# Audio tower on one core: VectorE's order of work in steps one and two of a unit, keys and values ahead of row numbers

## The edit

In VectorE's list of a unit `dve_kv` is called behind the mask of step 1, ahead of `dve_best16(v, 0)`, where it stood behind the mask of step 2; `dve_row_numbers` is called behind the mask of step 2, where it stood behind that of step 1. The instructions are the same, and so are all waits.

```diff
                     if p == 0:
                         lay.dve_candidates(v)
                     if p == 1:
+                        lay.dve_kv(v, k, other)
                         lay.dve_best16(v, 0)
+                    if p == 2:
                         lay.dve_row_numbers(v, (u + 1) % GROUPS == 0)
-                    if p == 2:
-                        lay.dve_kv(v, k, other)
                     if p == 3:
                         lay.dve_best16(v, 1)
                         lay.dve_places(v, 0)
```

## The computation

```python
def _pk(x, Wq_pk, pk_keys):
    b, n, _ = x.shape
    q = (x @ Wq_pk).reshape(b, n, P, HEADS, DIM_KEY).transpose(2, 0, 1, 3, 4)
    sim = jnp.einsum('pbnhd,pkhd->pbnhk', q, pk_keys)
    scores, idx = jax.lax.top_k(sim, PK_TOPK)          # 16 of 64 keys, in both halves
    ...
    final_scores, pk_idx = jax.lax.top_k(score, FINAL_TOPK)   # 16 of 256 sums
    final_indices = jnp.take_along_axis(index, pk_idx, axis=-1)
    final_scores = jax.nn.softmax(final_scores, axis=-1)
    return (final_scores, final_indices)
...
k = jnp.einsum('bnhk,bnhkd->bnhd', kv_scores, keys_table[ind])
v = jnp.einsum('bnhk,bnhkd->bnhd', kv_scores, values_table[ind])
sim = jnp.einsum('bihd,bjhd->bhij', q, k)
sim = jnp.where(causal, sim, neg)
attn = jax.nn.softmax(sim, axis=-1)
out = jnp.einsum('bhij,bjhd->bhid', attn, v)
out = out.transpose(0, 2, 1, 3).reshape(b, n, HEADS * DIM)
return out @ Wo
```

## Where the time went without the edit

| | us |
|---|---|
| time, median of 3 runs (4241.04 to 4243.45) | 4241.4 |
| time of the profiled execution | 4239.36 |
| its span in the profile | 4237.6 |
| TensorE busy | 3598.5 (85%) |
| VectorE busy | 3240.3 (76%) |
| ScalarE busy | 2207.6 (52%) |
| GpSimd busy | 1418.1 (33%) |
| 39 us around the middle of a turn (3121 to 3160): TensorE, VectorE, ScalarE, GpSimd busy | 35.42, 34.57, 25.69, 23.00 |

### Its profile

One profiled execution on the slowest core, in us unless ns is written; L12 is line 12 of the kernel. 1 busy time (PEld: TensorE's weight loads), 2 busy tenths in 40 slices (PEclk: granted clock), 3 DMA queues, 4 the chain that ended last, 5 costly groups with the idle time before them and its releaser, 6 DMA issues. The chain is left out here.

```text
span 4237.6 us, 58175 instructions
## 1 busy us (share of the span) xinstructions
PE 3598.5 (85%) x17882; PEld 2210.5 (52%) x17882; DVE 3240.3 (76%) x10431; ACT 2207.6 (52%) x4733; POOL 1418.1 (33%) x1565
## 2 busy tenths in 40 slices
PE   3688979797979898599898798899799888798896
PEld 2455555555555555355555455555455555455554
DVE  5475756666666766588988789888788898789886
ACT  3334343434343342366666566666566666666664
POOL 0000000000000000266555455556456556465654
PEclk9888879797979899699999899999899999999998
DMA  4000000000000000111111111111011111111112
GB/s 121 7 1 8 1 7 1 7 1 7 1 8 1 8 1 7 38 55 32 33 51 32 30 52 32 34 55 34 25 55 34 53 33 34 50 34 32 54 32 39
DMA packets 56666, 120.35 MB, mean 28 GB/s; under 512 B 27520, under 2 KB 35968, under 8 KB 53888
## 3 DMA queue, kind: packets, MB, share of 16 engines
q0 software_dynamic: 33280, 68.22, 6.4%
q1 hardware_dynamic: 22896, 46.15, 3.6%
q10 hardware_dynamic: 144, 1.82, 0.1%
HBM read 115.06 MB, written 1.05 MB: 27 GB/s over the span
## 5 line engine op out<-in xcount | busy, mean ns | idle before, releaser
L1652 PE MATMUL ps<-wts,table 128*128 128x384 f32 x4096 | 1542.7, 501 | 0.0
L1726 ACT ACTIVATE exps<-ps,shift 128x768 f32<-128x768 f32 x1024 | 920.7, 900 | 816.6 <-PE ps L1638 751.0
L1770 DVE SCALAR_TENSOR_TENSOR wts<-ps,exps 128x768 f32<-128x768 f32 x1024 | 979.0, 956 | 278.3 <-ACT exps L1726 67.1
L1881 POOL DMA_INDIRECT gathered<-table_rows_dram,rows x1040 | 991.8, 954 | 333.7 <-issue 319.8
L1652 PEld LDWEIGHTS ps<-wts,table 128*128 128x128 f32 x4096 | 775.3, 196 | 358.2 <-issue 32.1
L1638 PE MATMUL ps<-mixes,sel 128*128 128x384 f16 x2048 | 522.1, 338 | 223.9 <-DVE wts L1770 148.4
L2423 POOL IOTA order<- 128x54 int32 x1 | 0.2, 168 | 1727.4 <-PEq L2407 1727.4
L1906 POOL TENSOR_TENSOR gathered<-gathered 128x1024 f32<-128x1024 f32 (+2 forms) x192 | 278.7, 1452 | 686.2 <-DVE row_weights L1869 676.2
L1090 PE MATMUL ps<-path,tree_w 128*128 128x512 f16 x2040 | 485.6, 389 | 1.6 <-ACT path L1216 1.1
L1638 PEld LDWEIGHTS ps<-mixes,sel 128*128 128x128 f16 x2048 | 169.9, 102 | 494.9 <-DVE wts L1770 294.1
L1892 ACT ACTIVATE gathered<-gathered,row_weights 128x128 f32<-128x128 f32 x1024 | 362.5, 394 | 69.6 <-DMA gathered<-table_rows_dram,rows 68.0
(11 more groups left out here) (301 smaller groups left out, 5622.4 us busy)
## 6 DMA issues: line engine op xcount, KB each, us to landing
table<-table_dram SPq DMA_DIRECT2D x9, 2048.0 KB
gathered<-table_rows_dram,rows POOLq DMA_INDIRECT x1040, 2.5
front<-head_dram SPq DMA_DIRECT2D x66, 128.0 KB, 2.1
path<-tree_w_dram SPq DMA_DIRECT2D x16, 512.0 KB, 8.6
room<-win_dram SPq DMA_DIRECT2D x9, 640.0 KB, 3.8
path<-wide_dram SPq DMA_DIRECT2D x1, 1920.0 KB, 12.3
packed<-pack_dram ACTq DMA_DIRECT2D x1, 1774.0 KB, 12.5
wo<-head_dram SPq DMA_DIRECT2D x64, 16.0 KB
```

The source lines that it names most:

```text
L1652: pe.matmul(m.ps[:, 4 + u % 2, 0:NDENSE], m.table[:, table, c * 128:(c + 1) * 128], m.wts[:, (u * CHUNKS + c) % RING, :], start=c == 0, st ...
L1726: a.activation(m.exps[:, at, :], m.ps[:, at, 0:NDENSE], ACT.Exp, bias=m.shift[:, 0:1]).then_inc(s["exp"], 1)
L1770: v.scalar_tensor_tensor(m.wts[:, at, :], m.ps[:, sums, 0:NDENSE], 0.0, m.exps[:, sums, :], ALU.is_ge, ALU.mult).then_inc(s["weights"], 1)
L1881: pool.indirect_dma_start(m.gathered[:, place, r, :], None, m.dram["table_rows"], bass.IndirectOffsetOnAxis(m.rows[:, r:r + 1], 0)).then_i ...
```

## A guess before measuring

In the last layer neither engine alone sets the pace: TensorE and VectorE wait for each other in turn. VectorE's 0.6 us a unit over 64 units is 38 us: 4241.4 - 38 = 4203 us, 4188 to 4224 in 8 cases of 10.

## On the chip

The edit saved 1.2% of the run time.

The changed kernel takes 4196.7 us (median of 4 runs, 4193.9 to 4198.8) against 4242.4 us (4 runs, 4241.0 to 4256.5): a ratio of 0.9884, 95% interval 0.9862 to 0.9907, that is 46 us less.

The account below looks back on a forecast made before the run.

Parts of the forecast that it names:

- 0.6 us for a unit: Last layer, mask of step 4: VectorE free for it near 3126.8 instead of 3127.45 us, 0.6 us a unit.
- the 1.19 us that TensorE waits: TensorE's step 3 wait for multiplied keys and values should vanish; counted whole, 72 us would go.
- TensorE is held again at mask 9: TensorE waits 1.99 us for the mask of step 9, so the unit gains only what VectorE gains.
- the mask of step 3 come some 0.1 us later: VectorE, row numbers (0.93 us) and multiplication (0.68) exchanged: mask of step 3 starts some 0.1 us later than before.
- 64 units times 0.6 us is 38 us: Last layer: VectorE's gain of 0.6 us in each of 64 units, 38 us off 4241.4, giving 4203 us.
- The way to a slower kernel: Multiplication waits 0.8 us at step 1 for the previous unit's last products: about 4254 us; slower by over 0.2%: 0.04.

## Looking back

### Why the prediction was right, and the two terms that it lacked

**What made the kernel faster.** VectorE's multiplication of keys and values came too late for TensorE, which waited 1.19 us for it in nearly every unit, and handed the delay on to ScalarE and back to VectorE, which idled 0.76 us before mask 4. With the multiplication one mask earlier both waits are gone (88.0 to 15.9 us and 47.0 to 1.9 us in all) and the stretch from mask 1 to mask 4 takes 5.92 us instead of 6.61. A kernel in which the multiplication alone was moved took 4199.8 us, where the whole change takes 4196.7 and the kernel before some 4240; one in which the row numbers alone were moved took 4255.5.

**The gain of a unit is VectorE's, not TensorE's.** The prediction took 0.6 us for a unit, VectorE's share, and not the 1.19 us that TensorE waits, as TensorE is held again at mask 9. That was right, and the size was nearly so: 0.69 us in the traces, and again 0.69 us a unit with useless matmuls in TensorE's wait for mask 9 and half of the gathers left out (which makes the fourth sequence's output wrong and leaves the other work as it was). The prediction let the mask of step 3 come some 0.1 us later, which it does not (3.86 us behind mask 1 before, 3.85 after).

**64 units times 0.6 us is 38 us.** The sum came out near the 46 us measured, inside the range of 4188 to 4224 us. But that it came so near is in part luck. The prediction took everything behind mask 4 to be shifted as it stood, and put nothing down for two things there that changed, one by some 16 us and the other by some 19, in opposite directions. It also counted 64 units where the first of each of the four turns gains nothing.

- Late rows took back 0.27 us a unit from mask 4 to 9. GpSimd issues 16 gathers at 1.25 us each. They begin at a fixed place of the unit before, 7.3 to 7.5 us behind its mask 9, so what shortens the unit shortens their time. ScalarE waits for them 142.8 us instead of 68.0. In the changed kernel with useless matmuls in TensorE's wait for mask 9, the stretch took 14.27 us with all gathers and 13.77 with half of them left out.
- TensorE's clock gave 0.3 us a unit. Behind its wait of 2 us for mask 9 the granted clock fell in 43 of 64 units before and in 32 after, in one trace of each, and a unit in which it falls is 1.7 us longer. The Trainium skill (TensorE: Matmul & The Clock Gate, the section "What's actually happening") has this as a gate that passes half of the pulses when the array has lately been little busy; the trace agrees as to the two levels. That idle time brings the fall about was shown: with ten useless matmuls in that idle time it fell there in no unit, and the kernel before took 4181.0 instead of 4239.4 us.

**The two are linked.** A unit with the low clock gives the gathers 1.7 us more: in the changed kernel mask 4 to 9 takes 13.9 us in a unit that follows such a one, and 14.3 in the others. With the useless matmuls in both kernels the change is worth only some 11 us (4181.0 to 4170.0), and ScalarE's wait for rows is 147.2 and 214.2 us; around TensorE's waits for the queries, which such rows hold up, the clock fell in two units of the one and four of the other. With the useless matmuls and half of the gathers gone the change is worth 37 us (4129.3 to 4091.9), the forecast 38. Of what the change brought, some 23 us are the order's, after the gathers took their part (60 units times 0.39 us, the difference of units of the same clock), and some 19 us come from 11 units fewer with the low clock: 42 us, where the two traced executions differ by 41 and the medians by 46.

**The way to a slower kernel.** The prediction feared that the multiplication would wait at step 1 for the last products of the unit before. It doesn't: in the unit shown those products ended at 3095.34 us, the mask of step 1 started at 3095.77, and the multiplication at 3096.64, with no idle time between, and the trace shows VectorE idle ahead of it only once, at the start of a block.

**What stays open.** Why the clock fell in 32 units and not in 43. In the changed kernel TensorE idles 2.0 us at the same place, and of two neighbouring units with 2.00 and 1.99 us of it one kept its clock and the other didn't. The kernel with the multiplication alone moved has 33 such units, that with the row numbers alone moved 50. It is not chance unit by unit: in both traces the sequence of low and undisturbed units is the same in the first two turns. But the number seems to differ from one execution to the next as well. Of the 17 executions of the kernel before that list a clock beside the experiments, the fastest took 4225 us with a mean granted clock of 0.912, the slowest 4249 us with 0.906. Each count is from one trace, and no run here shows what sets it; so how much of the 19 us another execution would show is open.

### What to carry to other kernels

When engines with fixed orders wait for each other in turn, follow a saved wait around the ring: what was gained here is the smallest saving on it (0.69 us, of the 1.19 that TensorE no longer waits), up to the place where an engine is held again by something else. Then ask what runs beside the ring at a pace of its own; gathers issued one by one (here 20 us in a unit of 36) took back a part of the gain when the ring got shorter. And price a TensorE wait with the clock that follows it: here 2 us of idle time cost another 1.7 us in two units of three, and filling it with useless matmuls was worth 58 us in the kernel before, more than the change itself.

### What the runs showed of the hardware that was not expected

- Behind a wait of TensorE of 2.0 us, in units of which it is busy some nine tenths, the clock fell to its lower level in 43 of 64 units: four products of 128x384 in f32 then took 2.77 us instead of 1.45. Behind the same wait in the other units it stayed, and in one unit of the changed kernel (at 3925 us) it stayed behind a wait of 2.5 us for the queries.
- Ten matmuls of 128x384 in f16, whose result nobody reads, kept the granted clock at 1.00 from mask 9 to mask 12 in all 64 units of both kernels.
- A gather of 128 rows took GpSimd 0.95 us on average, with 0.30 us to the next; 16 of them are 20 us. The Trainium skill (DMA: Bandwidth & Descriptors, the section "SWDGE vs HWDGE vs iDMA") says that for DMAs from GpSimd its own cores compute the descriptors in software. No run here shows what the time goes into, only that halving the number of gathers took ScalarE's waits for rows from 214.2 to 31.3 us.
